# Attention over two images: filled-out weights for the maximum row, later weighted sums, a second bank for image 1, and the low parts of image 1's probabilities on VectorE

## What was changed

Four things change. The negated maxima go into column 0 of a zeroed 128-column tile, so that the matmuls of `max_row` have 128 columns of weights and write 128 partitions. At pair 3 the first two weighted sums of a turn come after both tiles' scores and maxima. In image 1's attention `pv_ps` has two banks, used in turn; in image 0's there is one, as before. In image 1's attention `p_lo` is subtracted by DVE, after the two maxima of each pair; in image 0's by POOL, as before. Beside that `y_acc` goes, and the scan's partial sums are kept in `u`, where the last one went before.

```diff
@@ -739,11 +739,12 @@
     z = m.sb(f"z{b}", [P, 2, W])
     mxp = m.sb(f"max_parts{b}", [P, 2, TC, NC])
     mx_sb = m.sb(f"maximum{b}", [P, 2, TC])
-    mneg = m.sb(f"max_neg{b}", [P, 2, TC], F16)
+    mneg = m.sb(f"max_neg{b}", [P, 2, TC, P], F16)
     rl = m.sb(f"sum_inv{b}", [P, 2, TC])
     sps = m.ps(f"s_ps{b}", [P, 2, BANK])
     mps = m.ps(f"max_ps{b}", [P, 2, BANK])
-    pvps = m.ps(f"pv_ps{b}", [P, BANK])
+    PV = 1 if scan else 2
+    pvps = m.ps(f"pv_ps{b}", [P, PV, BANK])
     misc = m.ps(f"misc_ps{b}", [P, BANK])
     out_ps = misc[:, 0:TC * OW].rearrange("p (t o) -> p t o", t=TC)
 
@@ -775,7 +776,6 @@
         da = m.sb("da1", [P, 3, W])
         hh = m.sb("h1", [P, HR, W])
         prod = m.sb("ch1", [P, HR, W])
-        acc = m.sb("y_acc", [P, W])
         bps = m.ps("b_ps1", [P, BANK])
         dbx = m.ps("dbx1", [P, BANK])
         landed = [m.sem(f"rows1_landed{k}") for k in range(XR)]
@@ -801,6 +801,13 @@
     def is_turn(T):
         return 0 <= T < NF
 
+    def low_part(engine, ops, n):
+
+        engine.wait_ge(exp_in, 2 * n + 2)
+        if n >= PR:
+            engine.wait_ge(pv_done, n - PR + 1)
+        ops.tensor_tensor(p_lo[:, n % PR], p32[:, n % PR], p_hi[:, n % PR], ALU.subtract).then_inc(lo_in, 1)
+
     with nc.Block() as block:
         if scan:
             @block.sync
@@ -861,9 +868,9 @@
                     pe.wait_ge(ql_in, T + LEAD + 1)
                 elif T >= 2:
                     pe.wait_ge(o_in, T - 1)
-                pe.wait_ge(mneg_in, R + 1)
+                pe.wait_ge(mneg_in, R + 2)
                 for i in range(TC):
-                    mm = nc.tensor.matmul(misc[0:1, i * P:(i + 1) * P], mneg[:, R % 2, i:i + 1], ident16[:],
+                    mm = nc.tensor.matmul(misc[:, i * P:(i + 1) * P], mneg[:, R % 2, i, :], ident16[:],
                                           start=True, stop=True)
                 mm.then_inc(row_ps, 1)
 
@@ -910,14 +917,15 @@
 
                 kp, j = divmod(kt, 2)
                 n = F * KP + kp
-                if kt == 0 and F:
-                    pe.wait_ge(z_in, F)
+                if kt == 0 and F >= PV:
+                    pe.wait_ge(z_in, F - PV + 1)
                 if j == 0:
                     pe.wait_ge(lo_in, n + 1)
                 hi, lo = p_hi[:, n % PR, j, :], p_lo[:, n % PR, j, :]
-                nc.tensor.matmul(pvps[:, 0:W], tok_hi[:, kt, :], hi, start=kt == 0, stop=False)
-                nc.tensor.matmul(pvps[:, 0:W], tok_hi[:, kt, :], lo, start=False, stop=False)
-                mm = nc.tensor.matmul(pvps[:, 0:W], tok_lo[:, kt, :], hi, start=False, stop=kt == NT - 1)
+                o = pvps[:, F % PV, 0:W]
+                nc.tensor.matmul(o, tok_hi[:, kt, :], hi, start=kt == 0, stop=False)
+                nc.tensor.matmul(o, tok_hi[:, kt, :], lo, start=False, stop=False)
+                mm = nc.tensor.matmul(o, tok_lo[:, kt, :], hi, start=False, stop=kt == NT - 1)
                 if j == 1:
                     mm.then_inc(pv_done, 1)
 
@@ -950,10 +958,13 @@
                             scores(T, 2 * kp + j)
                         if is_turn(T + MLEAD):
                             maxima(T + MLEAD, 2 * kp + j)
-                        if kp >= LAG and is_turn(T):
+                        if kp > LAG and is_turn(T):
                             weighted_sum(T, 2 * (kp - LAG) + j)
                         elif kp < LAG and is_turn(T - 1):
                             weighted_sum(T - 1, 2 * (kp + KP - LAG) + j)
+                    if kp == LAG and is_turn(T):
+                        weighted_sum(T, 0)
+                        weighted_sum(T, 1)
 
         @block.scalar
         def _(act):
@@ -998,7 +1009,7 @@
                         act.wait_ge(pv_done, (F + 1) * KP)
                         if F >= 2:
                             act.wait_ge(o_ps, F - 1)
-                        nc.scalar.copy(z[:, F % 2, :], pvps[:, 0:W]).then_inc(z_in, 1)
+                        nc.scalar.copy(z[:, F % 2, :], pvps[:, F % PV, 0:W]).then_inc(z_in, 1)
                     if kp == 4 and is_turn(T + 1):
                         R = T + 1
                         act.wait_ge(row_ps, R + 1)
@@ -1050,13 +1061,11 @@
                 v.wait_ge(y_ps, T + 1)
                 j, c = T % TU, T // TU
                 if j == 0:
-                    if T:
-                        v.wait_ge(y_in, T)
-                    nc.vector.tensor_copy(acc[:], misc[:, 0:W]).then_inc(y_in, 1)
+                    nc.vector.tensor_copy(u[:, c * W:(c + 1) * W], misc[:, 0:W]).then_inc(y_in, 1)
                 else:
                     v.wait_ge(y_in, T)
-                    to = acc[:] if j < TU - 1 else u[:, c * W:(c + 1) * W]
-                    nc.vector.tensor_tensor(to, misc[:, 0:W], acc[:], ALU.add).then_inc(y_in, 1)
+                    nc.vector.tensor_tensor(u[:, c * W:(c + 1) * W], misc[:, 0:W], u[:, c * W:(c + 1) * W],
+                                            ALU.add).then_inc(y_in, 1)
 
             def add_output(F):
 
@@ -1081,13 +1090,15 @@
                 for i in range(tile(F), tile(F) + TC):
                     nc.vector.bn_aggr(mv[:, i, :], stats[:, i, :])
 
+            nc.vector.memset(mneg[:], 0.0).then_inc(mneg_in, 1)
+            v.wait_ge(mneg_in, 1)
             for T in range(-LEAD, NF + 1):
                 R, M = T + 1, T + MLEAD
                 if is_turn(R):
                     v.wait_ge(mx_part, (R + 1) * NT)
                     nc.vector.tensor_reduce(mx_sb[:, R % 2, :], mxp[:, R % 2], AX.X, ALU.max).then_inc(mx_in, 1)
                     v.wait_ge(mx_in, R + 1)
-                    nc.vector.tensor_scalar(mneg[:, R % 2, :], mx_sb[:, R % 2, :], -1.0, None,
+                    nc.vector.tensor_scalar(mneg[:, R % 2, :, 0], mx_sb[:, R % 2, :], -1.0, None,
                                             ALU.mult).then_inc(mneg_in, 1)
                 for kp in range(KP):
                     for j in range(2):
@@ -1101,6 +1112,8 @@
                                 times_b(DT * T + kp)
                             else:
                                 advance(DT * T + kp)
+                    if not scan and is_turn(T):
+                        low_part(v, nc.vector, T * KP + kp)
                     if kp == 0 and is_turn(T + LEAD):
                         F = T + LEAD
                         v.wait_ge(qh_in, F + 1)
@@ -1126,16 +1139,11 @@
 
             if scan:
                 pool.wait_ge(c_in, NC)
-            for T in range(NF):
-                for kp in range(KP):
-                    if scan and kp:
-                        times_c(DT * T + kp - 1)
-                    n = T * KP + kp
-                    pool.wait_ge(exp_in, 2 * n + 2)
-                    if n >= PR:
-                        pool.wait_ge(pv_done, n - PR + 1)
-                    nc.gpsimd.tensor_tensor(p_lo[:, n % PR], p32[:, n % PR], p_hi[:, n % PR],
-                                            ALU.subtract).then_inc(lo_in, 1)
+                for T in range(NF):
+                    for kp in range(KP):
+                        if kp:
+                            times_c(DT * T + kp - 1)
+                        low_part(pool, nc.gpsimd, T * KP + kp)
 
 
 def expert_phase(nc, m, s, out):
```

## The computation

```python
# layer 0, per image (forward and reversed half)
dA  = jnp.exp(delta[..., None] * A)
dBx = (delta * xt)[..., None] * Bm[:, :, None, :]
h   = scan of  h = dA * h + dBx  along the pixels
y   = jnp.einsum('bldn,bln->bld', h, Cm) + Dp * xt
...
# layer 1, per image, 8 heads of width 128
t = _to_tokens(x)
qkv = _ln_t(t) @ w_qkv
scores = jnp.einsum('bhid,bhjd->bhij', q, k) * d ** (-0.5)
A = jax.nn.softmax(scores, axis=-1)
z = jnp.einsum('bhij,bhjd->bhid', A, v)
t = t + z.reshape(...) @ w_out + b_out
t = t + mixture_of_experts(_ln_t(t))
```

## Baseline

| what | value |
|---|---|
| time, median of three runs | 3112.78 us (3107.62 to 3116.27) |
| the profiled execution: its own time, its span | 3113.17 us, 3111.4 us |
| busy over the span: PE, DVE, ACT, POOL | 2803.8 us (90%), 2330.5 us (75%), 2404.7 us (77%), 2270.0 us (73%) |
| busy in image 0's attention, 1300 to 1600 us: PE, DVE, ACT, POOL | 290.68, 274.92, 280.19, 271.79 of 300 us |
| busy in image 1's attention, 2200 to 2500 us: PE, DVE, ACT, POOL | 297.22, 156.60, 268.40, 197.12 of 300 us |
| granted TensorE clock in these two stretches | 1.00, 1.00 |

### Its profile

The page is one execution under the profiler, slowest core; times in us unless marked ns, Lnnn a source line. Parts: engine busy times, 40 slices in busy tenths (PEclk is TensorE's granted clock), DMA queues, the critical chain, the costliest instruction groups (busy, mean ns, idle before and its releaser), DMA issues. The chain is left out here.

```text
span 3111.4 us, 49888 instructions
## 1 busy us (share of the span) xinstructions
PE 2803.8 (90%) x16000; PEld 1528.8 (49%) x16000; DVE 2330.5 (75%) x4429; ACT 2404.7 (77%) x4982; POOL 2270.0 (73%) x1681
## 2 busy tenths in 40 slices
PE   4477777779999999999999987999999999999988
PEld 2122222435555555555555544565555555555553
DVE  6699999869989999999999975555555555555549
ACT  4354444458999999999999984888898989898850
POOL 1499999738999999898999883666666666666630
PEclk8799999979999999999999997999999999999989
DMA  2566665334555555555555530000000000000000
GB/s 78 135 166 159 162 160 155 99 94 115 133 125 130 132 129 126 133 126 129 132 130 126 128 87 1 1 1 1 1 1 1 1 1 1 1 1 1 1 1 31
DMA packets 67256, 244.06 MB, mean 78 GB/s; under 512 B 12337, under 2 KB 23601, under 8 KB 66482
## 3 DMA queue, kind: packets, MB, share of 16 engines
q1 hardware_dynamic: 66994, 240.87, 30.7%
HBM read 234.93 MB, written 5.90 MB: 77 GB/s over the span
## 5 line engine op out<-in xcount | busy, mean ns | idle before, releaser
L1137 POOL TENSOR_TENSOR p_lo<-p,p_hi 128x768 f16<-128x768 f32 x864 | 1419.9, 1643 | 534.3 <-ACT p L1018 529.0
L1097 DVE TENSOR_REDUCE max_parts<-max_ps 128x1 f32<-128x384 f32 x1728 | 950.2, 554 | 581.2 <-PE max_ps L906 552.2
L1017 ACT ACTIVATE p_hi<-s_ps,escale 128x384 f16<-128x384 f32 x1728 | 1007.0, 583 | 186.4 <-PE s_ps L896 116.3
L1018 ACT ACTIVATE p<-s_ps,escale 128x384 f32<-128x384 f32 x1728 | 1000.1, 579 | 0.0
L918 PE MATMUL pv_ps<-p_hi,tok_hi 128*128 128x384 f16 x1728 | 564.5, 327 | 45.7 <-ACT z L1001 45.0
L906 PE MATMUL max_ps<-xT_hi,q_hi 128*128 128x384 f16 x1728 | 574.4, 334 | 12.9 <-DVE max_parts L1097 12.9
L894 PE MATMUL s_ps<-q_hi,xT_hi 128*128 128x384 f16 x1728 | 565.7, 327 | 4.3 <-ACT p L1018 3.4
L895 PE MATMUL s_ps<-q_lo,xT_hi 128*128 128x384 f16 x1728 | 563.9, 326 | 0.0
L896 PE MATMUL s_ps<-q_hi,xT_lo 128*128 128x384 f16 x1728 | 563.9, 326 | 0.0
L920 PE MATMUL pv_ps<-p_hi,tok_lo 128*128 128x384 f16 x1728 | 563.5, 326 | 0.0
L919 PE MATMUL pv_ps<-p_lo,tok_hi 128*128 128x384 f16 x1728 | 563.5, 326 | 0.0
(11 more groups left out here) (194 smaller groups left out, 3036.1 us busy)
## 6 DMA issues: line engine op xcount, KB each, us to landing
rows<-rows_dram SPq DMA_DIRECT2D x384, 384.0 KB, 5.0
dx_rows<-rows_dram SPq DMA_DIRECT2D x256, 256.0 KB, 4.2
dx_rows<-rows_dram SPq DMA_DIRECT2D x64, 128.0 KB, 3.0
xin<-in_xin SPq DMA_DIRECT2D x1, 2304.0 KB
xres<-in_xin SPq DMA_DIRECT2D x2, 1152.0 KB, 7.6
out<-out_sb SPq DMA_DIRECT2D x8, 256.0 KB, 2.0
wqkvT<-in_wqkvT SPq DMA_DIRECT2D x1, 1536.0 KB, 6.6
rows_dram<-delta SPq DMA_DIRECT2D x2, 576.0 KB, 5.6
```

Source lines behind the costliest of these rows:

```text
L1017: nc.scalar.activation(p_hi[:, n % PR, j, :], src, ACT.Exp, scale=sc).then_inc(exp_hi, 1)
L1018: nc.scalar.activation(p32[:, n % PR, j, :], src, ACT.Exp, scale=sc).then_inc(exp_in, 1)
L1097: nc.vector.tensor_reduce(mxp[:, M % 2, i, c:c + 1], mps[:, j, 0:W], AX.X, ALU.max).then_inc(mx_part, 1)
L1137: nc.gpsimd.tensor_tensor(p_lo[:, n % PR], p32[:, n % PR], p_hi[:, n % PR], ALU.subtract).then_inc(lo_in, 1)
```

## Timing with the edit

Change in run time: -1.2%.

The changed kernel takes 3077.86 us (median of six runs, 3073.51 to 3084.03) against 3114.24 us (six runs of the kernel before, 3107.62 to 3118.83): a ratio of 0.9884, with a 95% interval of 0.9869 to 0.9899, 36.4 us less. The profiled execution spans 3075.9 us instead of 3111.4 us.

A forecast was written before the change was run, and what follows sets the result against it. The prediction took PE to bound both attentions. It summed 24 (image 0's order) + 18 (image 1's gap) + 8 (wide weights) - 17 (move to DVE) = 33 us gained, so 3080 us, range 3045 to 3110 us.

The forecast's parts named there:

- PE bounds both attentions, and what shortens its gaps is the gain.: Both images' attentions: PE's matmuls follow each other at 0.17 us almost throughout, while DVE, ACT and POOL have gaps.
- 24 us from the order: Image 0, before a turn's first weighted sum: four matmuls go ahead of PE's wait for z, 0.5 us in 48 turns.
- the second bank takes all of the 0.37 us: Image 1, at the copy of z: PE's gap is 0.54 us instead of 0.17; the second bank removes it, 18 us.
- The wide weights, 0.1 us a turn in each image: Maximum row, both images: wider weights may save the idle time around the change of tile, 8 us together.
- The subtraction on DVE: Image 1: 0.95 us each; output additions make a maximum late, PE waits some 0.35 us once a turn, 17 us lost.
- POOL gains nothing by being freed.: Image 1: moving the subtraction to DVE frees POOL, which no one waited for, so this by itself gains nothing.
- The way to slower: Image 1: subtraction awaits its pair's last exponential, holding the maxima; PE stalls in most pairs, 86 us, 3165 us; slower 0.11.

## Review

### Why the prediction was right, and where it was not

The main cause of the gain: two matmul groups of the weighted sums no longer stand between PE and work that it could do while ACT copies `z`. With that order alone the kernel took 3067.52 us, 1.6% less than before, 29.1 us of it in image 0's attention and 16.3 us in image 1's. The whole change took 3077.86 us, because the move of the subtraction to DVE gave about 20 us back in image 1: with the subtraction back on POOL it took 3057.09 us.

The mechanism that was predicted (PE's own gaps bring the gain, a new wait of PE for DVE costs part of it) is the one that the runs show. That the total came as near as 3080 us against 3077.86 is in part luck: the order in image 0 and the wide weights in image 1 gave some 5 us more each than was counted, the wide weights in image 0 gave 4 us less, and image 1's gap at the copy of `z` and the move to DVE came out 1 and 3 us worse.

- "PE bounds both attentions, and what shortens its gaps is the gain." It held in image 1, where the gains add up: the later sums alone gave 16.3 us, the wide weights alone 9.3, both together 25.6. In image 0 it held for the kernel before, and no longer with the order changed, as the next point shows.
- Image 0: 24 us from the order, since four matmuls fill the wait for `z` but busy ACT and DVE let only 0.5 us through, and about 4 from the wide weights, 28 in all; 28.8 measured. The sum came out right by luck, while its parts did not. The order alone gave 29.1 us, 0.61 us a turn, nearly all of the four matmuls' 0.65: the deduction for ACT and DVE was too large. The gap was also larger than the 0.72 us that were counted from PE's wait alone: from start to start, as it was counted in image 1, PE lost 1.04 - 0.16 = 0.88 us, of which 0.21 are left after the change. The wide weights alone gave 9.5 us, but with the order changed they added nothing (1129.4 us both with and without them). The traces show where that went: with the order alone, PE's weight loads ahead of the scores waited 35.2 us of 800 for ACT's exponentials and 10.5 us at the change to the one-column weights; with the wide weights too they waited 41.6 us for ACT and not at the change. A gap that is closed in front of another wait only lengthens that wait here. What sets image 0's 1129 us now was not tried apart: ACT, DVE and POOL are busy 759, 747 and 744 of 800 us there.
- Image 1, "the second bank takes all of the 0.37 us", 18 us. The size was near, the step was wrong: the later order alone took 16.3 us off with one bank, and with order and wide weights in place one bank or two made 1023.6 and 1023.2 us. Four matmuls of 0.16 us, 0.65 us together, are longer than the 0.37 us to be filled, so nothing was left for the bank. The two measures were aimed at the same gap, and the prediction gave the gain to the one that was not needed.
- The wide weights, 0.1 us a turn in each image. This term was mis-sized: 0.19 us (9.3 us over image 1's turns). The prediction counted the idle time ahead of the three matmuls and left out the 0.09 us that are saved behind their start. The trace gives 0.52 us from neighbour to neighbour with one-column weights and 0.33 us with 128 columns. The Trainium skill's page "TensorEngine Tiling (Array Packing)", section Key Properties, says that a change of the tiling mode drains TensorE. The trace is in keeping with that, as the loading of the one-column weights starts only 0.26 us after the matmul before them; whether these weights are such a change of mode no run here shows.
- The subtraction on DVE: 0.95 us each, PE waiting some 0.35 us once a turn where the three output additions fall between two maxima, 17 us lost. Measured: 957 ns each; PE starts 0.35 us late, once a turn, behind the output additions; and 19.7 us lost, 17 of them as 0.36 us in each turn and the rest in the first and last turns. The place and the mechanism were right. The 0.35 us was luck in part, as the prediction's own terms (2.1 us for the pair and 0.9 for the additions, against 2.5) would have made it 0.5. A third bank for the maxima took the loss away with the subtraction still on DVE (3052.85 us), so the cause is the bank that comes free late, and not DVE's busy share of 85%.
- "POOL gains nothing by being freed." Nothing showed a gain from it: the move by itself made the kernel before 0.5% slower, and once a third bank had taken the loss away a turn of image 1 took 21.82 us with the subtraction on either engine.
- The way to slower, a stall in most pairs of image 1, did not come: PE waited in one pair of nine. DVE waited 88.2 us of 800 for the last exponential of its pair, and even so reached the maxima in time, except behind the output additions.

Image 1 in one line: 16.3 us from the order, 9.3 from the wide weights, 0.4 from the second bank and 19.7 lost to the move make 6.3 us, the 6.3 us measured; predicted were 18 + 4 - 17 = 5.

### What to carry to other kernels

Before a second buffer is spent on a gap, see whether independent work of the same engine can go ahead of the wait: here four matmuls put forward did what the bank was for. Work that is moved to an engine with time to spare can be paid for by what stands behind it in that engine's program, here the next maxima; look not at the busy share but at the longest run of operations between two uses of a shared bank, and give that bank one more copy if the run is longer. And gains at several gaps add up only while the same engine stays the one that everyone waits for, as in image 1 and not in image 0.

### What the hardware showed that was not expected

One of DVE's smallest operations, the negation of 3 maxima per partition, took 172 ns on average in image 1 before and 173 after, but 619 ns on average in image 0 after (447 before; 616 with the later sums alone, whose output tile is as before), where POOL is busy 280 of 300 us. The means hold a few long ones: the median in image 0 is 0.41 us after and 0.25 before. Two places in the timelines of the kernel after, POOL's and DVE's, show it:

```profile
1208.71 0.99 POOL L1137 TENSOR_TENSOR ch<-h,xt 128x384 f32<-128x384 f32 x1
1209.13 0.17 DVE L1099 TENSOR_REDUCE maximum<-max_parts 128x3 f32<-128x18 f32 x1
1209.33 0.40 DVE L1101 TENSOR_SCALAR max_neg<-maximum 128x3 f16<-128x3 f32 x1
```

```profile
701.59 1.63 POOL L809 TENSOR_TENSOR p_lo<-p,p_hi 128x768 f16<-128x768 f32 x1
703.20 0.99 POOL L1137 TENSOR_TENSOR ch<-h,xt 128x384 f32<-128x384 f32 x1
704.15 3.23 POOL L809 TENSOR_TENSOR p_lo<-p,p_hi 128x768 f16<-128x768 f32 x2
```

```profile
702.12 0.17 DVE L1099 TENSOR_REDUCE maximum<-max_parts 128x3 f32<-128x18 f32 x1
702.33 5.08 DVE L1101 TENSOR_SCALAR max_neg<-maximum 128x3 f16<-128x3 f32 x1
```

At 1209.33 the negation ends at 1209.73, just after POOL's operation ends at 1209.70. At 702.33 it ends at 707.41, just after POOL's four operations in a row end at 707.38: it was held for 5 us. In image 0 after, 46 of the 48 negations run beside a POOL operation, and each of them ends 0.02 to 0.03 us after a POOL operation has ended; the two that run beside none take 0.17 us, as all do in image 1. The reduction ahead of it, on the same engine and as small, took 0.17 us both times while POOL worked, and never more in image 0. The Trainium skill's page "SBUF — State Buffer", section Who interferes with whom, says that VectorE's tensor_scalar can use a pair of SBUF ports that it shares with GpSimd, where the later one is blocked until the other's instruction ends, and that tensor_reduce never does so on this chip; the trace agrees in kind, and shows a block through four instructions of POOL. What these holds cost in time was not tried.
